# Another order of the same work in two attention phases of a four-phase transformer kernel

**Trace summary.** The page is one execution under the profiler, slowest core; times in us unless marked ns, Lnnn a source line. Parts: engine busy times, 40 slices in busy tenths (PEclk is TensorE's granted clock), DMA queues, the critical chain, the costliest instruction groups (busy, mean ns, idle before and its releaser), DMA issues. The chain is left out here.

```text
span 2212.2 us, 47196 instructions
## 1 busy us (share of the span) xinstructions
PE 2030.8 (92%) x16753; PEld 1062.4 (48%) x16753; DVE 1801.0 (81%) x3160; ACT 1457.9 (66%) x3202; POOL 1192.0 (54%) x1306
## 2 busy tenths in 40 slices
PE   6999996999999999999999999956999999999876
PEld 3666661444444444444444444433455555555343
DVE  6777763899888898888988888868888888888544
ACT  5777742777677777677777677733777777777741
POOL 5544424566687666776667866312555555554410
PEclk9999995999999999999999999976999999999997
DMA  2000000000000000000000000002212221222166
GB/s 82 6 2 2 2 2 16 1 1 0 0 0 0 0 0 0 0 0 0 0 0 0 0 0 1 1 11 67 65 52 64 53 63 54 62 54 65 39 205 197
DMA packets 69568, 64.62 MB, mean 29 GB/s; under 512 B 9153, under 2 KB 59938, under 8 KB 69410
## 3 DMA queue, kind: packets, MB, share of 16 engines
q1 hardware_dynamic: 68498, 61.70, 9.5%
q10 hardware_dynamic: 912, 0.79, 0.1%
HBM read 44.90 MB, written 17.56 MB: 28 GB/s over the span
## 5 line engine op out<-in xcount | busy, mean ns | idle before, releaser
L737 POOL TENSOR_TENSOR b_vprod<-b_xvg,b_wv 128x1280 f32<-128x1280 f32 x124 | 320.0, 2601 | 274.0 <-DVE b_wv L1034 270.4
L1757 DVE TENSOR_REDUCE c_nmax<-banks 128x2 f32<-128x1024 f32 (+3 forms) x512 | 395.0, 816 | 48.7 <-PE banks L1624 46.4
L773 ACT ACTIVATE b_prob<-banks,b_nmax 128x512 f32<-128x512 f32 x512 | 350.4, 697 | 39.8 <-DVE b_nmax L1005 39.8
L1005 DVE TENSOR_REDUCE b_nmax<-banks 128x2 f32<-128x1024 f32 x256 | 307.2, 1220 | 67.9 <-PE banks L892 51.8
L1514 ACT ACTIVATE c_ex<-banks 128x512 f32<-128x512 f32 x512 | 278.5, 598 | 99.3 <-PE banks L1639 98.2
L1440 POOL TENSOR_SCALAR_AFFINE_SELECT c_ex<-c_ex 128x256 f32<-128x256 f32 x512 | 200.3, 406 | 265.0 <-ACT c_ex L1514 234.4
L784 ACT ACTIVATE b_probT<-banks 128x512 f32<-128x512 f32 x512 | 289.0, 612 | 74.3 <-PE banks L902 74.3
L902 PEld LDWEIGHTS banks<-ident,b_prob 128*128 128x128 f32 x2048 | 227.4, 142 | 164.0 <-ACT b_probT L784 86.4
L892 PE MATMUL banks<-b_k,b_q 64*128 64x512 f32 x1024 | 272.1, 635 | 14.3 <-ACT b_prob L773 11.4
L902 PE MATMUL banks<-ident,b_prob 128*128 128x128 f32 x2048 | 276.7, 278 | 3.4 <-ACT b_probT L784 3.4
L913 PE MATMUL banks<-b_probT,b_v 128*64 128x512 f32 x1024 | 275.5, 617 | 0.0
(11 more groups left out here) (265 smaller groups left out, 3637.2 us busy)
## 6 DMA issues: line engine op xcount, KB each, us to landing
d_w<-in_L_ffn_w SPq DMA_DIRECT2D x12, 1024.0 KB, 14.5
c_stack<-c_parts SPq DMA_DIRECT2D x186, 64.0 KB, 2.0
c_k<-c_stack SPq DMA_DIRECT2D x124, 96.0 KB
c_q<-c_stack SPq DMA_DIRECT2D x64, 96.0 KB
x<-in_L_attn_x SPq DMA_DIRECT2D x16, 256.0 KB, 2.8
early_w<-in_L_ffn_w SPq DMA_DIRECT2D x4, 1024.0 KB, 16.8
out<-x SPq DMA_DIRECT2D x16, 256.0 KB, 3.7
c_q<-c_shifts SPq DMA_DIRECT2D x64, 12.0 KB
```

Source lines behind the costliest of these rows:

```text
L737: own.ran(nc.gpsimd.tensor_tensor(vprod[:, heads], xvg[:, i, 0:VC].rearrange("p (a e k) -> p a e k", a=1, e=E).to_broadcast([P, H // 2, E, ...
L773: nc.scalar.activation(prob[:, par, hh, i, :], PS[:, 2 * (i % 2) + hh, :], ACT.Exp, bias=nmax[:, par, i, hh:hh + 1], accum_out=den[:, h + ...
L1005: nc.vector.tensor_reduce(nmax[:, pr % 2, i, :], PS[:, 2 * (i % 2):2 * (i % 2) + 2, :], AX.X, ALU.max, negate=True).then_inc(max_ready, 1)
L1757: last = nc.vector.tensor_reduce(nmax[:, hf, t, hh:hh + 2], PS[:, buf:buf + 2, c0:c0 + (t + 1) * P], AX.X, ALU.max, negate=True)
```

**Timings so far.**

| what | value |
|---|---|
| median of three runs | 2213.14 us (2212.89 to 2216.27) |
| the profiled execution, time and span | 2213.92 us, 2212.2 us |
| busy TensorE (matmul) | 2030.8 us, 92% |
| busy VectorE | 1801.0 us, 81% |
| busy ScalarE | 1457.9 us, 66% |
| busy GpSimd | 1192.0 us, 54% |

**Computes.**

```python
# second phase: 8 heads of 64, 5 experts, 2 chosen
q = (x @ Wq).reshape(b, t, h, dh).transpose(0, 2, 1, 3)
k = (x @ Wk).reshape(b, t, h, dh).transpose(0, 2, 1, 3)
gl_v = (x @ Ws).reshape(b, t, h, e)
wv = _topk_mask(gl_v, SEL) * jax.nn.sigmoid(gl_v)
xv = jnp.einsum('btd,edk->btek', x, Wv)
v = jnp.einsum('bthe,btek->bhtk', wv, xv)
scores = jnp.einsum('bhid,bhjd->bhij', q * scale, k)
probs = jax.nn.softmax(scores, axis=-1)
attn = jnp.einsum('bhij,bhjd->bihd', probs, v)
mask_o = _topk_mask((x @ Wd).reshape(b, t, h, e), SEL)
out = jnp.einsum('bthe,bthk,ekd->btd', mask_o, attn, Wo)
# third phase: 16 heads, 3 numbers of q and k per head, a bias of rank one, causal
dot_scores = jnp.einsum('bhtd,bhsd->bhts', q3, k3) * scale
geo_bias = q_on_dir[..., :, None] * k_on_dir[..., None, :]
scores = jnp.where(causal, dot_scores + geo_bias, -jnp.inf)
attn = jax.nn.softmax(scores, axis=-1)
out = jnp.einsum('bhts,bhsd->bhtd', attn, v)
out = out.transpose(0, 2, 1, 3).reshape(b, t, c) @ wo
```

**Modification.** In the third phase the small uses, and with them GpSimd's and VectorE's pieces, go to other pairs of heads. TensorE's order of fills, scores, output products and small uses within a pair was one pattern for all eight pairs; it is now one for even and another for odd pairs. ScalarE takes the output bank and the second part of the projection before a pair's last exponential instead of after it, and VectorE takes a pair's late small use always before the third maxima. In the second phase some small uses and sums stand at other places of the table, and ScalarE's last exponential and small use of every half pair stand ahead of the moves. No arithmetic is changed, only the order.

```diff
--- before.py
+++ after.py
@@ -599,14 +599,14 @@
     TURN, ATT, MISC = 4, 6, 7
     STEPS = 2 * T
 
-    USES = {0: "xnT", 1: "v0", 2: "back2", 4: "v1", 5: "v2", 6: "v3", 7: "q0", 9: "k1", 10: "q1", 11: "q2", 13:
-            "back3", 16: "k0", 18: "y0", 19: "y1", 20: "y2", 21: "out", 22: "back0", 24: "back1", 29: "q3", 30:
-            "k3", 31: "k2"}
-    PIECES = {1: ["stats"], 2: ["prodA2", "prodB2"], 4: ["first_sum2", "xn"], 6: ["take_v0", "beats", "count1",
-              "count2"], 8: ["count3", "count4", "take_v1"], 10: ["pick"], 11: ["second_sum2"], 13: ["prodA3",
-              "prodB3", "first_sum3"], 16: ["second_sum3"], 18: ["weights0"], 19: ["weights1"], 23: ["add_out",
-              "prodA0", "prodB0"], 25: ["second_sum0", "prodA1"], 26: ["prodB1"], 27: ["weights2"], 28:
-              ["first_sum1"], 29: ["weights3"], 31: ["second_sum1"]}
+    USES = {0: "xnT", 1: "v0", 2: "back2", 4: "v1", 5: "v2", 6: "v3", 7: "q0", 10: "k1", 11: "q1", 12: "q2", 13:
+            "back3", 16: "k0", 17: "y0", 18: "y1", 19: "y2", 20: "out", 22: "back0", 26: "back1", 29: "q3", 30:
+            "k2", 31: "k3"}
+    PIECES = {2: ["prodA2", "prodB2", "stats"], 3: ["first_sum2"], 4: ["xn"], 6: ["take_v0", "beats", "count1",
+              "count2"], 8: ["count3", "count4", "take_v1"], 9: ["pick", "second_sum2"], 13: ["prodA3", "prodB3",
+              "first_sum3"], 14: ["second_sum3"], 18: ["weights0", "weights1"], 23: ["add_out", "prodA0",
+              "prodB0"], 25: ["second_sum0"], 26: ["prodA1"], 27: ["prodB1", "weights2"], 28: ["first_sum1"], 31:
+              ["second_sum1", "weights3"]}
     POOL_TILES, DVE_TILES = (0, 1), (2, 3)
     FEWER = T - len(POOL_TILES)
     OF_BEFORE = {"back2", "back3", "y0", "y1", "y2", "out", "prodA2", "prodB2", "first_sum2", "second_sum2",
@@ -858,11 +858,11 @@
                         small(2 * i + 2)
                         exp_ahead(i, 1)
                         exp_ahead(i + 1, 0)
+                        exp_ahead(i + 1, 1)
                         if i == T - 2 and not (kind == "first" and p == 0):
                             pair_att(g - 1, (p - 1) % PAIRS, read_by(b, p, kind))
-                        exp_ahead(i + 1, 1)
+                        small(2 * i + 3)
                         move(i + 1, 0)
-                        small(2 * i + 3)
                         move(i + 1, 1)
 
             for n, name in enumerate(PROLOGUE):
@@ -1234,15 +1234,15 @@
             put(4, 0, "back0")
             put(6, 1, "back1")
         if 1 <= n <= B:
-            put(1, 0, "back2")
-            put(3, 0, "back3")
-            put(3, 1, "turn")
-            put(5, 1, "out")
+            put(0, 0, "back2")
+            put(2, 0, "back3")
+            put(2, 1, "turn")
+            put(3, 1, "out")
         if n + 1 < B:
             put(4, 1, "c0")
         if n + 2 < B:
             put(1, 1, "proj")
-            put(2, 1, "v")
+            put(5, 1, "v")
         if n + 3 < B:
             put(7, 1, "xnT")
         return us
@@ -1485,13 +1485,13 @@
                 for p in range(PAIRS):
                     if 0 <= kind < B:
                         causal(n, p)
-                    if p == 0 and 0 <= kind < B:
+                    if p == 1 and 0 <= kind < B:
                         c_parts(n, 1, use_of(n, kind, "c1") + 1)
-                    if p == 0 and 0 <= kind and kind + 1 < B:
+                    if p == 3 and 0 <= kind and kind + 1 < B:
                         place_v(n + 1, (kind + 1) % 2, misc_base(n, kind))
                     if p == 2 and kind + 2 < B:
                         third_part(n + 2)
-                    if p == 2 and kind + 3 < B:
+                    if p == 1 and kind + 3 < B:
                         ln(n + 3)
                     if p == 5 and kind + 1 < B:
                         c_parts(n + 1, 0, use_of(n, kind, "c0") + 1)
@@ -1580,23 +1580,26 @@
             run_use("xnT", 1, 3)
 
             def step(n, kind):
-                for p in range(PAIRS):
-                    here = 0 <= kind < B
-                    name, m = use_at(n, kind, p, 0)
+                def small(p, late):
+                    name, m = use_at(n, kind, p, late)
                     if name:
                         run_use(name, batch_of(name, n), m)
-                    if here:
-                        for i in range(5):
+
+                def exponentials(p, first, end):
+                    if 0 <= kind < B:
+                        for i in range(first, end):
                             exps(n, p, i)
-                    if p == 2 and kind + 2 < B:
-                        second_part(use_of(n, kind, "proj") + 1)
-                    if p % 2 == 1 and p >= 3 and here:
+                for p in range(PAIRS):
+                    small(p, 0)
+                    exponentials(p, 0, 4)
+                    if p % 2 == 1 and p >= 3 and 0 <= kind < B:
                         take_out(n, p // 2 - 1)
                     if p == 1 and 1 <= kind <= B:
                         take_out(n - 1, GROUPS - 1)
-                    name, m = use_at(n, kind, p, 1)
-                    if name:
-                        run_use(name, batch_of(name, n), m)
+                    if p == 2 and kind + 2 < B:
+                        second_part(use_of(n, kind, "proj") + 1)
+                    exponentials(p, 4, 5)
+                    small(p, 1)
 
             steps_of(step)
 
@@ -1719,31 +1722,48 @@
                         out_part(n, p // 2 - 1, p % 2, second_half, par)
                     if p < 2 and 1 <= kind <= B:
                         out_part(n - 1, GROUPS - 1, p, second_half, nxt)
-                for p in range(PAIRS):
-                    here = 0 <= kind < B
-                    if here:
-                        second(n, p, 0, par)
+
+                def last_fill(p):
                     if kind + 1 < B:
                         fill(n + 1, p, 2, nxt)
-                    if here:
-                        second(n, p, 1, par)
-                    meet(p, 0)
-                    name, m = use_at(n, kind, p, 0)
+
+                def scores(p, i):
+                    if 0 <= kind < B:
+                        second(n, p, i, par)
+
+                def small(p, late):
+                    name, m = use_at(n, kind, p, late)
                     if name:
                         run_use(name, batch_of(name, n), m)
-                    if here:
-                        second(n, p, 2, par)
+
+                for p in range(0, PAIRS, 2):
+                    last_fill(p)
+                    scores(p, 0)
+                    scores(p, 1)
+                    meet(p, 0)
+                    scores(p, 2)
+                    scores(p, 3)
+                    small(p, 0)
+                    meet(p, 1)
                     ahead(p, 0)
-                    if here:
-                        second(n, p, 3, par)
+                    scores(p, 4)
+                    scores(p, 5)
+                    small(p, 1)
+                    ahead(p, 1)
+                    p += 1
+                    scores(p, 0)
+                    scores(p, 1)
+                    meet(p, 0)
+                    last_fill(p)
+                    small(p, 0)
+                    scores(p, 2)
+                    scores(p, 3)
+                    ahead(p, 0)
                     meet(p, 1)
                     ahead(p, 1)
-                    if here:
-                        second(n, p, 4, par)
-                        second(n, p, 5, par)
-                    name, m = use_at(n, kind, p, 1)
-                    if name:
-                        run_use(name, batch_of(name, n), m)
+                    scores(p, 4)
+                    scores(p, 5)
+                    small(p, 1)
 
             steps_of(step)
 
@@ -1841,26 +1861,21 @@
                         name, m = use_at(n, kind, p, late)
                         if name in ("c0", "c1", "proj", "out") or (name and name[:4] == "back"):
                             run_use(own, name, batch_of(name, n), m)
+                def maxima(p, i):
+                    if kind + 1 < B:
+                        largest(n + 1, p, i)
                 for p in range(PAIRS):
-                    here = kind + 1 < B
+                    if p == 7 and 1 <= kind < B:
+                        gate_stats_of(own, n, n - 1, use_of(n, kind, "out"))
+                    if p == 1 and kind + 3 < B:
+                        stats_of(own, n + 3)
                     take(p - 1, 0)
-                    if here:
-                        largest(n + 1, p, 0)
-                        largest(n + 1, p, 1)
+                    maxima(p, 0)
+                    maxima(p, 1)
+                    take(p - 1, 1)
                     if p == 4 and kind + 3 < B:
                         xn_of(n + 3)
-                    if p == 7 and 1 <= kind < B:
-                        gate_stats_of(own, n, n - 1, use_of(n, kind, "out"))
-                    if p == 2 and kind + 3 < B:
```

(10 more changed lines are left out.)

**After the run.** Faster: a run takes 2.4% less time than it did.

The changed kernel takes 2160.51 us (median of four, 2157.41 to 2164.24) against 2213.01 us: 52.5 us less, a ratio of 0.9761 with a 95% interval of 0.9743 to 0.9780. It is faster, by more than four times the forecast gain of 12 us.

The account below looks back on a forecast made before the run. The prediction took TensorE and how soon its banks come free to bound the third phase, VectorE close behind. From 2213 us it took 12 (11 third phase, 1 second), giving 2201 us, range 2182 to 2217.

Parts of the forecast that it names:

- The second phase was called worth 1 us: Second phase: TensorE idles 9.4 us in 400, some 24 us in all; small shifts move a twentieth, 1 us gained.
- the small shifts: Second phase: ScalarE issues one exponential earlier, a small use before two moves, sums earlier on VectorE; together 1 us gained.
- The third phase was called worth 11 us: Third phase: TensorE's idle time, 7.3 us in 200, makes 21 us over the 580 us loop; half goes, 11 us.
- The mechanism named: Third phase, TensorE: a fill before a pair's first scores should hide the wait for the previous pair's last exponential, 0.16–0.22 us.
- its counterweight: Third phase: third and fourth scores are now adjacent, so the fourth can wait for the second exponential; no size given.
- The other side that was named: Second phase: small use ahead of moves delays them, 0.4 us at 56 places, 22 us; 2235 us; chance of slower 0.20.

**Why the prediction was right in its direction and wrong in its size.**

The kernel went from 2213.01 to 2160.51 us, 52.5 us less. The forecast was 2201 us, with a range of 2182 to 2217, so the direction was right and the size was not. The cause has two halves. In the second phase the new tables of small uses and sums shorten VectorE's chain of work, which set the length of a batch, by shortening its waits for GpSimd: with both tables put back the kernel took 2186.16 us, 25.7 us more. In the third phase TensorE's new order does it: with the old order alone put back it took 2186.60 us, 26.1 us more. The two phases follow each other, and the two amounts add up to 51.7 of the 52.5 us.

**The second phase was called worth 1 us; it was worth 26.** This is the step that failed most. The forecast read TensorE's 9.4 us of idle time in 400 as all there was to win, and took a twentieth of it, as if TensorE bound the phase. Before the change it did not. A batch took 67.97 us. With the old tables and GpSimd's long instructions cut to a few elements it took 65.48 us, with no less work on TensorE (busy 399.74 of 400 us; 2154.49 us in all). What set the 67.97 us was VectorE, for whose last sum TensorE's transposes had to wait. Who waited for whom between 700 and 1100 us (us in total, times, longest), in the kernel before, with both tables put back, and after the change:

```profile
PE banks L942 <- DVE b_y L1078: 3.8, 5, 0.8
```

```profile
PE banks L942 <- DVE b_y L1078: 8.4, 6, 1.4
```

```profile
PE banks L942 <- DVE b_y L1078: 1.9, 6, 0.3
```

With GpSimd cut short no such wait is left. VectorE was busy 357.89 us of 400, and a good part of that busy time was waiting. Here a product of 40 elements and the instruction of GpSimd beside it, in the timeline of the kernel before (start, duration):

```profile
848.87 4.62 POOL L737 TENSOR_TENSOR b_vprod<-b_xvg,b_wv 128x1280 f32<-128x1280 f32 x2
849.30 0.19 DVE L1051 RECIPROCAL b_rden<-b_den 128x8 f32<-128x8 f32 x1
849.53 1.72 DVE L1052 TENSOR_TENSOR b_w<-b_mo,b_rden 128x40 f32<-128x40 f32 x1
```

Two of GpSimd's products last 4.62 us from 848.87, and the first of them ends halfway, at about 851.2; the product of 40 elements ends at 851.25. In eight batches of the kernel before, all 32 of these products took over 0.4 us and ended within 0.07 us of the end of a GpSimd instruction. The new tables do not take VectorE's work away, but the products meet GpSimd's instructions otherwise:

```profile
883.04 0.20 DVE L1052 TENSOR_TENSOR b_w<-b_mo,b_rden 128x40 f32<-128x40 f32 x1
883.19 4.62 POOL L737 TENSOR_TENSOR b_vprod<-b_xvg,b_wv 128x1280 f32<-128x1280 f32 x2
883.37 0.20 DVE L1051 RECIPROCAL b_rden<-b_den 128x8 f32<-128x8 f32 x1
883.60 1.97 DVE L1052 TENSOR_TENSOR b_w<-b_mo,b_rden 128x40 f32<-128x40 f32 x1
```

One of these two is through in 0.20 us, just as GpSimd begins. Over a batch, which has four of them, these products fell from 5.55 to 3.65 us, 1.9 us of the 2.07 us that a batch lost. VectorE's whole busy time fell by as much as the phase did: 25.8 us, where the phase lost 26.4. The windows of the phase, before and after:

```profile
core 0: us, PE busy (x) PEld busy (x) DVE busy (x) ACT busy (x) POOL busy (x), PEclk, DMA share, GB/s
376.00:1441.00 1065.00, 1036.24 (x5227) 498.18 (x5226) 938.68 (x1117) 761.34 (x1841) 696.70 (x375) 0.99 0.00 0
```

```profile
core 0: us, PE busy (x) PEld busy (x) DVE busy (x) ACT busy (x) POOL busy (x), PEclk, DMA share, GB/s
376.00:1415.00 1039.00, 1022.80 (x5226) 496.76 (x5223) 912.87 (x1116) 758.93 (x1839) 715.75 (x375) 1.00 0.00 0
```

The Trainium skill, page "SBUF — State Buffer", section "Who interferes with whom", says that a VectorE instruction with two inputs in SBUF contends with a GpSimd instruction that reads SBUF, and that a reduction never does. The trace agrees: the products of 40 elements and the sums, which have two such inputs, fall from 1382 to 200 ns and from 2024 to 1481 ns when GpSimd has no long instruction, while the row maxima, a reduction that here reads a bank, take 1220 ns with and without it. Products of the same 1280 elements as the sums, of which one input comes from a bank and not from SBUF, take 1486 and 1485 ns.

Which entries of the tables matter is not settled. With the old tables and only the last sum ahead of the transposes moved early, the kernel took 2184.38 us and a batch 67.98 us; so that move by itself holds none of it. That the milder meeting with GpSimd was aimed at is not shown either.

**ScalarE's earlier exponential in the second phase**, which the forecast named among the small shifts, is worth 5.7 us with the new tables: with the copy of the attention bank ahead of it again the kernel took 2166.21 us. With the old tables ScalarE's new order as a whole is worth nothing: a batch of 67.98 us against 67.97.

**The third phase was called worth 11 us, half of TensorE's 21 us of idle time; it was worth 23 to 26.** Here TensorE makes scores for the present batch in two banks in turn, six to a pair of heads, ScalarE takes their exponentials, and scores wait until the exponential of the scores before last is done; "fills" are TensorE's scores for the next batch. The mechanism named was a fill placed between a pair's last scores and the next pair's first, which hides the wait for the last exponential. The idle time of 0.16 to 0.22 us did go, but that was not where the gain came from: with the fill taken away again and all else as changed, the idle time returned and the kernel took 2159.34 us, no longer than with it. The wait had moved: the third and fourth scores, 0.69 us with the fill, took 0.40 us without. In the timeline of the changed kernel the first two exponentials end at 1703.25 us, and of the four matmuls of the third and fourth scores the third, the first of the fourth scores, starts at 1703.30. This is the wait that the forecast named as its counterweight:

```profile
1702.16 1.09 ACT L1514 ACTIVATE c_ex<-banks 128x512 f32<-128x512 f32 x2 [1.11 <-PE banks L1642]
```

```profile
1703.00 0.69 PE L1642 MATMUL banks<-c_q,c_k 64*128 64x384 bf16 x4
```

Scores and exponentials form a ring over two banks, and in these two kernels a wait taken out at one place of it is served at the next. That the direction came out right is in part luck, since the wait that was to be hidden was worth 0.12 us of the 1.70 us that a batch lost.

**What counted was which work stands between two scores of the ring**, which the forecast held only as a counterweight (third and fourth scores now adjacent, a cost). The first two scores of a pair, one on each half of the rows, run together: 0.38 us for both against 0.39 for one alone. With the third fill back between them in the kernel that has no fill between pairs (2159.34 us), a batch took 1.06 us more and the kernel 19.7 us more (2179.02 us), while TensorE's idle time stayed (1.10 us a batch against 1.07); in odd pairs this also took the fill away from ahead of the third scores, and the two are not told apart. A fill between the third and fourth scores of the changed kernel instead cost 11.5 us (2171.99 us), and no cost of the split itself shows; it left the fifth scores waiting for an exponential, 0.21 us at four places of a batch. With ScalarE's old order in this phase, the last exponential ahead of the copies, the kernel took 2166.38 us, 5.9 us more. These costs are not to be added, since each was measured with the others in place, and how the 1.70 us that a batch of this phase lost divide among them is not shown.

**Idle time was taken for the upper bound.** Before the change TensorE's idle time comes to 1.6 us in a batch of the second phase (9.39 us in 400) and 1.3 us in one of the third (7.33 in 200), and 2.07 and 1.70 us were won. A short wait ahead of a matmul can stand in the busy time, as the four matmuls with 0.69 and 0.40 us show; so here the idle time in the profile was no upper bound of what another order could win.

**The other side that was named did not come.** In the second phase a small use of ScalarE now stands ahead of both of its copies out of the banks of turned probabilities (L784); late copies were to hold up TensorE and give 2235 us. TensorE's weight loads did wait longer for these copies, 118.7 us of the launch against 86.4, but they overlap the matmuls, and the idle time of the matmuls fell from 9.4 to 1.9 us in 400. ScalarE's own idle time ahead of the copies is 73.2 us after against 74.3 before.

**What to carry to other kernels.**

When one engine is busy at 98% and another at 89%, look inside the busy time of the second: an instruction that takes 0.20 us by itself and 1.38 us on average is waiting, and one run with the suspected partner silenced tells what binds. In a ring of two buffers between two engines, do not price a single wait; ask what the next wait on the ring will be, and look for which work stands between two uses of it. ScalarE's order was worth nothing while VectorE set the batch, and a part of it nearly 6 us once it did not; so measure the parts of a change in both surroundings.

**What the runs showed of the hardware.**

VectorE's product of 40 elements a row took 0.20 us alone and up to 1.99 us beside a GpSimd instruction, and then ended within 0.07 us of its end. A sum of 1280 elements a row with both inputs in SBUF took 1481 ns alone and 2024 ns on average in the kernel with GpSimd's long instructions. Two bf16 matmuls of 512 columns on different halves of the rows took 0.38 us together, and one alone 0.39. In the timeline of the kernel before, a score on the second half of the rows starts at 1702.76, ahead of the last three mask matmuls of the fill (1702.77), which stand before it in the program; so it is in 86 of 87 such places between 1600 and 2000 us, by up to 0.09 us. The Trainium skill, page "TensorE: Matmul & The Clock Gate", section "The mechanism", says that matmuls start and end in the order of the program; by the starts in this trace, where scores and fills use both halves of the rows, that does not quite hold:

```profile
1702.66 0.26 PE L1624 MATMUL banks<-c_mask_ts,c_pick 64*128 64x128 bf16 x3
1702.76 0.38 PE L1639 MATMUL banks<-c_q,c_k 64*128 64x512 bf16 x1
1702.77 0.27 PE L1624 MATMUL banks<-c_mask_ts,c_pick 64*128 64x64 bf16 x3
```
